# Two attentions as one run of sixteen rounds, with projections inside the rounds

### What is the reference?

```python
h = layernorm(x, ln1_s, ln1_b)
q, k, v = split(h @ w_qkv + b_qkv, 3)                  # self-attention
x = x + attention(q, k, v, ltor_mask) @ w_ao + b_ao
h = layernorm(x, ln2_s, ln2_b)
q = h @ w_q + b_q                                      # cross-attention
k, v = split(context @ w_kv + b_kv, 2)
x = x + attention(q, k, v, cross_mask) @ w_co + b_co
h = layernorm(x, ln3_s, ln3_b)                         # then the feed-forward

def attention(q, k, v, mask):                          # a head at a time
    scores = q @ k.T / sqrt(16)
    scores = scores * mask - 10000.0 * (1.0 - mask)
    return softmax(scores) @ v
```

### What was edited?

One function, `layer3_attentions`, takes the place of both calls. It runs sixteen rounds, eight for the self-attention and eight for the cross-attention, without a barrier between them. Ahead of the rounds only the keys of the first four sequences and the queries and values of the first two are projected. The projections of each further pair of sequences (256 tokens) are jobs in the steps of the rounds, and so are the norms of each pair, for the cross-attention and for the first four sequences of the feed-forward's norm. Jobs, norms, turned heads and output products share PSUM bank 7 one after another. ScalarE evicts the jobs and the norms. The output product comes 10 steps behind the round's first group, results are turned in the banks of the probabilities, and the masked scores have six buffers instead of five. GpSimd splits the weights of the cross-attention during the first three rounds and makes the low part of the normed features. The core of the diff:

```diff
-                layer3_attention(env, "sa", "ln1", "ln2", L3["L3_xattn_w_qkv"], None, "b_qkv", None,
-                                 env.free["L3_xattn_b_ao"], L3["L3_xattn_w_ao"], env.mask_self, False)
-            if until >= 6:
-                layer3_attention(env, "ca", "ln2", "ln3", L3["L3_xattn_w_q"], L3["L3_xattn_w_kv"], "b_q", "b_kv",
-                                 env.free["L3_xattn_b_co"], L3["L3_xattn_w_co"], env.mask_cross, True)
+                layer3_attentions(env, L3["L3_xattn_w_qkv"], L3["L3_xattn_w_q"], L3["L3_xattn_w_kv"],
+                                  (L3["L3_xattn_w_ao"], L3["L3_xattn_w_co"]), env.mask_self, env.mask_cross)
...
+    ROUNDS, GROUPS, PAIRS, NORMS = 2 * B, 8 * B, B, B + 2
+    PAIR = 2 * S
+    NM = 6
...
+        SB, TB, XB, DB = env.bank[0:4], env.bank[4:6], env.bank[6], env.bank[7]
...
+        results_step = {4 * r + 5: r for r in range(ROUNDS)}
+        back_step = {4 * r + 6: r for r in range(ROUNDS)}
+        heads_step = {4 * r + 8: r for r in range(ROUNDS)}
+        out_step = {4 * r + 10: r for r in range(ROUNDS)}
+        norm_step = {8 * p - 15: p for p in range(2, NORMS)}
+        job_step = {0: (QUERY, 1), 3: (VALUE, 1)}
+        for p in range(2, PAIRS):
+            job_step.update({8 * p - 11: (KEY, p), 8 * p - 9: (QUERY, p), 8 * p - 5: (VALUE, p)})
...
+        shared_before = {use[:2]: shared[i - 1] for i, use in enumerate(shared) if i >= 1}
...
+        @block.gpsimd
+        def _(pool):
...
+            for r in range(ROUNDS):
+                for j in range(TILES):
+                    add_shift(4 * r + j)
+                p, odd = (r + 4) // 2, r % 2
+                if p < NORMS and not odd:
+                    norm_rstd(p)
+                if p < NORMS and odd:
+                    h_low(p)
+                if r + 2 < ROUNDS:
+                    stage(r + 2)
+                if r == 0:
+                    add_bias(0, 4, 0)
+                if r < 3:
+                    cross_weights(r)
+                if p < PAIRS and odd:
+                    pool.wait_ge(pair_normed, 2 * (p - 1))
+                    add_bias(*seqs(p), p // 4)
...
+        @block.tensor
+        def _(pe):
...
+            def job(which, p):
+                if which != VALUE and p >= 2:
+                    wait(pe, h_lo_done, p - 1)
+                if p >= 4:
+                    pe.wait_ge(cross_lo, 3)
+                shared_bank_free(pe, "job", (which, p))
+                project(DB, which, p).then_inc(job_up, 1)
...
+            project(TB[0], KEY, 0).then_inc(first_up, 1)
+            pe.wait_ge(first_lo, 2)
+            project(TB[1], QUERY, 0).then_inc(first_up, 1)
+            project(DB, KEY, 1).then_inc(first_up, 1)
+            pe.wait_ge(wv_lo, 1)
+            project(XB, VALUE, 0).then_inc(first_up, 1)
+            scores(0)
+            for s in range(LAST_STEP + 1):
+                if s % 4 == 0 and s // 4 + 1 < ROUNDS:
+                    scores(s // 4 + 1)
...
+                if s < GROUPS:
+                    turn(s)
...
+                if 1 <= s <= GROUPS:
+                    values(s - 1)
+                if s in back_step:
+                    turn_back(back_step[s])
+                if s in heads_step:
+                    turn_heads(heads_step[s])
+                if s in out_step:
+                    out_product(out_step[s])
+                if s in norm_step:
+                    turn_norm(norm_step[s])
+                if s in job_step:
+                    job(*job_step[s])
...
+        @block.scalar
+        def _(act):
...
+            for s in range(LAST_STEP + 1):
+                if s < GROUPS:
+                    exponents(s)
+                if s in results_step:
+                    evict_results(results_step[s])
+                if 1 <= s <= GROUPS:
+                    evict_probs(s - 1)
+                if s - 1 in heads_step:
+                    evict_heads(heads_step[s - 1])
+                if s - 1 in norm_step:
+                    evict_norm(norm_step[s - 1])
+                if s - 1 in job_step:
+                    evict_job(*job_step[s - 1])
...
+        @block.vector
+        def _(dve):
...
+            def between(r, slot):
+                if slot == 1:
+                    if 2 <= r < ROUNDS + 2:
+                        normalise(r - 2)
+                    if 3 <= r < ROUNDS + 3:
+                        add_out(r - 3)
+                    if r % 2 == 0 and (r + 4) // 2 < NORMS:
+                        norm_stats((r + 4) // 2)
+                    if r % 2 == 1 and (r + 3) // 2 < NORMS:
+                        h_high((r + 3) // 2)
+                elif slot == 3:
+                    if r % 2 == 0 and (r + 4) // 2 < NORMS:
+                        norm_apply((r + 4) // 2)
...
+            for r in range(ROUNDS + 3):
+                g = 4 * r
+                on = r < ROUNDS
+                if on:
+                    apply_mask(g)
+                    apply_mask(g + 1)
+                    apply_mask(g + 2)
+                    maximum(g)
+                between(r, 0)
+                if on:
+                    apply_mask(g + 3)
+                    maximum(g + 1)
+                between(r, 1)
+                if on:
+                    maximum(g + 2)
+                between(r, 2)
+                if on:
+                    maximum(g + 3)
+                between(r, 3)
```

More of the change, by code:

```diff
@@ L1945, in layer0, with layer3_attentions @@
                                                   env.free["L0_xattn_beta"]))
-def layer3_attention(env, name, ln, next_ln, w_q, w_kv, b_q, b_kv, b_out, w_out, mask, per_sequence):
-    heads, hd = 16, HD3
+def layer3_attentions(env, w_qkv, w_q, w_kv, w_outs, mask_self, mask_cross):
+    nc = env.nc
+    HEADS, HD, TILES, ROWS, W, SHARE = 16, HD3, 4, 32, 32, 2
+    ROUNDS, GROUPS, PAIRS, NORMS = 2 * B, 8 * B, B, B + 2
+    SCALE = float(HD) ** -0.5
+    PAIR = 2 * S
+    NM = 6
     L3 = "L3_xattn_"
@@ L1953, in layer3_attention @@
         sb = env.scoped(stack)
[L1954 to L1989, removed]
@@ L1990, in layer3_attention, with parts @@
-        short_head_attention(env, name, heads, hd, heads, mask, per_sequence, True,
-                             env.head_mask16, q_all, k_all, v_all, w_out, bv, before,
-                             ahead=(env.col(L3 + next_ln + "_s"), env.col(L3 + next_ln + "_b")))
+        q_all, k_all = env.w_ff2["L2_xattn_w_fc1"], sb("at_k", [P, KC, TOK])
+        v_all = sb("at_v", [P, B, HEADS, W])
+        xn, full = sb("at_xn", [P, 2, D]), sb("at_full", [P, KC, PAIR])
+        def parts(name):
+            return sb(name + "_hi", [P, KC, D], F32R), sb(name + "_lo", [P, KC, D], F32R)
@@ new lines, in layer3_attentions @@
+        QUERY, KEY, VALUE = range(3)
+        raw = [[w_qkv[:, :, k * D:(k + 1) * D] for k in range(3)],
+               [w_q[:, :, :], w_kv[:, :, 0:D], w_kv[:, :, D:2 * D]]]
+        hi, lo = zip(*[zip(*[parts(f"at_w{layer}{k}") for k in range(3)]) for layer in range(2)])
+        masked = sb("at_masked", [P, NM, 4, S])
+        probs = sb("at_probs", [P, 4, 4, S])
+        group_mask = sb("at_group_mask", [P, SHARE])
+        keys = sb("at_keys", [P, 2, KC, SHARE, S])
+        shift_self, shift_cross = sb("at_shift_self", [P, 1, S]), sb("at_shift_cross", [P, B, S])
@@ new lines, in layer3_attentions @@
+        nmax = sb("at_nmax", [P, NM, 4])
+        probsT = sb("at_probsT", [P, 4, 4 * S])
+        results = sb("at_results", [P, 2, 4 * S])
+        rinv = sb("at_rinv", [P, 2, HEADS])
+        heads_out = sb("at_heads_out", [P, 2, D])
+        heads_outT = sb("at_heads_outT", [P, 2, KC * S])
+        stats, mv, ve, rstd = env.norm_stats
+        SB, TB, XB, DB = env.bank[0:4], env.bank[4:6], env.bank[6], env.bank[7]
+        sem = lambda s: env.sem("at_" + s)
+        first_hi, first_lo, wv_hi, wv_lo = sem("first_hi"), sem("first_lo"), sem("wv_hi"), sem("wv_lo")
@@ new lines, in layer3_attentions @@
+        cross_hi, cross_lo = sem("cross_hi"), sem("cross_lo")
+        pads_made, mask_made, shift_done = sem("pads_made"), sem("mask_made"), sem("shift_done")
+        first_up, first_act, first_dve = sem("first_up"), sem("first_act"), sem("first_dve")
+        staged, shifted, bias_added = sem("staged"), sem("shifted"), sem("bias_added")
+        scores_up = [sem(f"scores_up{j}") for j in range(TILES)]
+        masked_done, max_done, exp_done = sem("masked"), sem("max"), sem("exp")
+        turned, turned_out, pv_done = sem("turned"), sem("turned_out"), sem("pv")
@@ new lines, in layer3_attentions @@
+        results_out, turned_back, rinv_done, normed = sem("results_out"), sem("turned_back"), sem("rinv"), sem("normed")
+        heads_turned, heads_turned_out = sem("heads_turned"), sem("heads_turned_out")
+        out_up, added = sem("out_up"), sem("added")
+        stats_done, rstd_done, pair_normed = sem("stats"), sem("rstd"), sem("pair_normed")
```

(272 more changed lines are left out.)

63 lines of the change are left out of this document (added).

### What does the profiler show before the change?

One profiled execution on the slowest core, in us unless ns is written; L12 is line 12 of the kernel. 1 busy time (PEld: TensorE's weight loads), 2 busy tenths in 40 slices (PEclk: granted clock), 3 DMA queues, 4 the chain that ended last, 5 costly groups with the idle time before them and its releaser, 6 DMA issues. The chain is left out here.

```text
span 1092.4 us, 21530 instructions
## 1 busy us (share of the span) xinstructions
PE 964.2 (88%) x7045; PEld 793.8 (73%) x7045; DVE 669.8 (61%) x1758; ACT 563.0 (52%) x1582; POOL 405.6 (37%) x458
## 2 busy tenths in 40 slices
PE   6878888799999999969999999997887776777689
PEld 5745556699999899858999998985685544644468
DVE  3268887556565665674555666567945565466582
ACT  2357775355545455424455554543403986398540
POOL 2198973502221122232202222002505862486250
PEclk9879999899999999989999999998998999899989
DMA  3530002101101111101001100001300000000001
GB/s 109 85 118 1 2 2 88 35 6 40 40 11 31 35 38 38 40 1 40 11 30 39 38 10 0 0 1 61 116 1 1 1 1 1 1 1 2 1 1 39
DMA packets 30578, 30.46 MB, mean 28 GB/s; under 512 B 2955, under 2 KB 29478, under 8 KB 30502
## 3 DMA queue, kind: packets, MB, share of 16 engines
q1 hardware_dynamic: 29158, 28.34, 8.8%
q10 hardware_dynamic: 1344, 1.15, 0.3%
HBM read 28.43 MB, written 1.05 MB: 27 GB/s over the span
## 5 line engine op out<-in xcount | busy, mean ns | idle before, releaser
L1530 ACT ACTIVATE la_probs<-bank,la_nmax 128x129 f32<-128x129 f32 x256 | 92.1, 366 | 227.3 <-DVE la_nmax L1610 227.3
L1618 DVE COPY la_probsT<-bank 128x256 f32<-128x256 f32 x128 | 53.8, 421 | 156.2 <-PE bank L1423 156.2
L1313 POOL CAST la_wo_hi<-la_wo_raw 128x512 fp32r<-128x512 f32 x16 | 11.0, 685 | 348.5 <-PE bank L89 348.3
L87 PE MATMUL bank<-la_wo_hi,la_o_lo 128*128 128x256 f32 x256 | 82.5, 322 | 1.2 <-DVE x L1641 1.2
L1626 DVE TENSOR_SCALAR la_probs_n<-la_probs,la_rinv 128x129 f32<-128x129 f32 x256 | 79.9, 355 | 4.5
L1436 PE MATMUL bank<-la_probsT,la_v 128*128 128x128 f32 x512 | 79.4, 278 | 3.1 <-DVE la_o_lo L1634 2.6
L1409 PE MATMUL bank<-la_kT,la_qT 128*128 128x130 f32 x512 | 78.9, 276 | 1.9 <-ACT la_qT L1514 1.0
L87 PE MATMUL bank<-la_w_hi,ctx_lo 128*128 128x256 f32 x256 | 72.5, 283 | 1.6 <-ACT la_v L1521 1.6
L863 POOL TENSOR_TENSOR a_masked<-a_masked,a_nmax 128x512 f32<-128x512 f32 x64 | 65.3, 1042 | 19.8 <-DVE a_nmax L1058 17.9
L89 PE MATMUL bank<-la_w_hi,ctx_hi 128*128 128x256 f32 x256 | 72.3, 283 | 0.0
L88 PE MATMUL bank<-la_w_lo,ctx_hi 128*128 128x256 f32 x256 | 72.3, 282 | 0.0
(11 more groups left out here) (337 smaller groups left out, 2979.4 us busy)
## 6 DMA issues: line engine op xcount, KB each, us to landing
la_w_raw<-in_L_xattn_wq SPq DMA_DIRECT2D x16, 256.0 KB, 2.9
la_w_raw<-in_L_xattn_wk SPq DMA_DIRECT2D x16, 256.0 KB, 3.2
la_w_raw<-in_L_xattn_wv SPq DMA_DIRECT2D x16, 256.0 KB, 3.5
la_wo_raw<-in_L_xattn_wo SPq DMA_DIRECT2D x16, 256.0 KB, 2.7
L_xattn_w_fc<-in_L_xattn_w_fc SPq DMA_DIRECT2D x2, 1024.0 KB, 13.6
L_xattn_w<-in_L_xattn_w SPq DMA_DIRECT2D x2, 1024.0 KB, 9.5
ctx_tok<-in_ctx ACTq DMA_DIRECT2D x1, 1024.0 KB, 8.2
x<-in_x SPq DMA_DIRECT2D x1, 1024.0 KB, 7.5
```

The source lines that it names most:

```text
L87: pe.matmul(out, ll, rh, start=start and k == 0, stop=False)
L1530: ins = act.activation(probs[:, b % 2, h, 0:S + 1], SB[b % 2][:, h * T:h * T + S + 1], ACT.Exp, bias=nmax[:, b % 2, h:h + 1], accum_out=de ...
L1618: dve.tensor_copy(probsT[:, (b - LT) % 2, :], TB[:, 0:2 * S]).then_inc(turned_out, 1)
```

### How fast was the old version?

| | us |
|---|---|
| median of 3 executions | 1093.99 (1091.4 to 1094.56) |
| the profiled execution | 1094.12 |
| its span in the trace | 1092.4 |
| TensorE busy | 964.2 (88%) |
| VectorE busy | 669.8 (61%) |
| ScalarE busy | 563.0 (52%) |
| GpSimd busy | 405.6 (37%) |

### What was expected?

ScalarE was taken to set the pace; entry 14, long rounds 125, last rounds 27.6 and exit 15 us sum to 182 instead of 216 us, a gain of 34. Predicted 1059 us, range 1041 to 1080 us.

### Did it help?

Run time went down by 2.6%.

The changed kernel takes 1064.18 us (median of 4, 1062.96 to 1065.37) against 1093.31 us of the kernel before (median of 4): a ratio of 0.9735 with a 95% interval of 0.9716 to 0.9754, so 29 us less. Its profiled execution took 1064.11 us, with a span of 1062.4 us.

A forecast was written before the change was run, and what follows sets the result against it.

The forecast's parts named there:

- the step that carried the forecast: Around the two attention blocks: the change removes one entry and one exit and most of the first entry.
- the entry: Before the first row maximum: shrinks from 21 to an estimated 14 us, as fewer sequences are projected ahead.
- the last exit: After the last row maximum: shrinks from 20 to 15 us, norm done inside and output product five steps earlier.
- a round grow from 8.5 to 10 us for 12.5 rounds: Rounds carrying projections: 10 us each for 12.5 rounds, 125 us; the last 3.25 stay at 8.5 us, 27.6 us.
- 8.9 us of work on ScalarE: Inside a round: ScalarE's 7.5 us gain 1.4 us of results to evict, some 8.9 us.
- 9 us on TensorE: Inside a round: TensorE's 6.6 us gain 2.1 us of matmuls and some transposes, 9 us.
- today's 1 us of handing over: Inside a round of 8.5 us: about 1 us is handing over between engines, taken as unchanged.
- 152.6 were reckoned: All rounds, first to last row maximum: forecast at 152.6 us, against 66.2 + 64.7 us before.
- 0.69 us for 512 columns: ScalarE's added evictions: four results of 512 columns per pair of sequences at 0.69 us, 1.4 us a round.
- work of the busier engine plus 1 us: Round length: ScalarE sets the pace; some 8.9 to 9 us of work with today's hand-over gives 10 us.
- a lock-step on the shared PSUM bank: TensorE and ScalarE wait on one bank every step: rounds 12.5 us, kernel 1104 us; chance of slower 0.07.
- a further danger: GpSimd and VectorE get work as well and could add to the slowdown; no size given.

### Why was the prediction right, and where a term was off?

**The main cause.** The kernel became 29 us faster because 57.1 us in which the attentions of the last layer were being filled or drained went, and only 28.5 us came back in the rounds, which now carry the projections. Before, 85.2 us of the 216.1 us lay outside the stretches between first and last row maximum; after, 28.1 us of 187.5 us do. The last 1.3 us are the feed-forward behind, 57.4 us against 58.7. That a run without barrier removes the second entry and the first exit and shortens the first entry was the step that carried the forecast, and it held: the entry was put at 14 us and took 12.2, the last exit at 15 and took 15.9, the 43.6 us between the attentions went whole. This is read from the two traces. No kernel was run with the barrier and the second entry alone put back, and what the other parts of the change do inside the rounds (the output product five steps earlier, the sixth buffer of masked scores) was not measured by itself.

The page "Perfetto Trace Analysis" of the Trainium skill says, in its section "Optimization Strategy", that a kernel whose most-contended engine changes over time may be improved by interleaving its regimes. The traces agree as far as they go: in the first entry TensorE was busy 16.1 of 21.1 us and ScalarE 9.4, in the rounds ScalarE 39.5 of 45 us and TensorE 34.7, and the kernel that interleaves the two is 29 us faster. Which part of this is the interleaving and which the missing barrier was not measured.

**The rounds.** The forecast let a round grow from 8.5 to 10 us for 12.5 rounds, from 8.9 us of work on ScalarE, 9 us on TensorE and today's 1 us of handing over. This is the term that was mis-sized: a long round took 10.67 us. All rounds together took 159.4 us where 152.6 were reckoned, 6.8 us more; against that the entry and the feed-forward took 3.1 us less than reckoned and the exit 0.9 more, and 1059 became 1064. ScalarE's work came to 87.38% of 10.67 = 9.3 us where 8.9 were reckoned, in part since evictions come in pieces of 256 columns (two for a norm took 1.04 us, where 0.69 us for 512 columns was reckoned). Its waiting came to 1.35 us where 1 was taken. That 1 us had been read off the average round of 8.5 us. In the steady rounds before, of 9.35 us, ScalarE already waited 1.66 us for the value product, which stood on TensorE behind an output product and the next scores. So like for like a long round grew by 1.3 us and not by 2.1, and the wait that binds the rounds after was to be seen in the trace before. That the total came within 5 us of the forecast is in part luck, since the shorter entry and feed-forward hid almost half of what the rounds took more.

**What pays for the projections.** With the projections inside the rounds left out, the kernel took 1040.9 us and a round 8.58 us: the projections cost 23 us, and 22 of the 28.5 us that the rounds took more went with them. That a round could be had for "work of the busier engine plus 1 us" was too simple, though. The round is a chain through two engines, each of which works through its instructions in program order: 5.8 us on ScalarE from the eviction of the results to the eviction of the third group's probabilities, then 4.6 us on TensorE from the fourth group's transpose through projection, scores and the next transpose to the value product that completes the results. In these runs work cost what it added to its engine's link. Moving the projections' evictions, 9.9 us in 100, from ScalarE to VectorE gave 0.16 us a round, and ScalarE waited 10.6 us longer instead; only the rounds in which a key's eviction had stood in ScalarE's link fell, from 10.68 to 10.34 us. TensorE then waited 2.9 us in 100 for VectorE, so this run alone does not rule out ScalarE's evictions. Taking 8 of 12 matmuls out of each projection gave 1.07 us a round, where the one projection in TensorE's link saves 8 x 0.12 = 0.96 us; ScalarE was then busy 95.72 us of 100. Evicting a projection after the next exponents gave nothing: 10.2 us of wait moved from ahead of the projection to ahead of the results. Putting the next scores behind the value product gave 0.3 us a round, and both orders together 0.8 us a round and a kernel of 1056.36 us, with the same work. So part of the price, 7 to 8 us, is the order of the instructions and not the work. Of the remaining 1.3 us a round over the 8.58 us without projections it stays open what is order and what is ScalarE's own work, which then fills 94.06 us of 100.

The same page of the Trainium skill, in its section "Identifying the Most-Contended Engine", takes the engine with the highest occupancy as the bottleneck and says to optimise it first. For TensorE it sets the busy share of the matmuls aside and looks at that of the weight loads, here 63 us of 100, so as far as that share tells it points to ScalarE with 87. Relieving ScalarE by 9.9 us gave 0.16 us a round and relieving TensorE of matmuls 1.07, so for this chain through two engines the measurement speaks against the rule. The advice in the section "Optimization Strategy" of that page, to find what blocks the engine at each of its gaps, fits better, but one step was not enough: filling ScalarE's wait for the projection gave nothing, and only with the scores moved out of TensorE's stretch did it help.

**The other side.** The strongest way to a slower kernel was a lock-step on the shared PSUM bank with rounds of 12.5 us. It did not come: in 100 us of long rounds TensorE waited only 1.6 us for an eviction of that bank (0.9 us ahead of a projection and 0.7 us ahead of a norm, both for turned heads), a long round took 10.67 us, and with the projections left out and the bank still shared by heads, output products and norms it took 8.58 us. What binds TensorE and ScalarE together is the chain through results and probabilities, which use other banks; the projection takes part in it by its time on TensorE. GpSimd and VectorE, named as a further danger, are busy 75 and 70 us of 100 and end no long wait of ScalarE: in those 100 us it waited for TensorE alone.

### What carries over to other kernels?

Where a kernel runs the same pipeline several times with a barrier between, count what lies between the last and the first turn of it: here 43.6 us, larger than all that the projections cost inside the rounds. Read a round's length and its waits off the steady rounds and not off an average that holds the filling: here 9.35 us with 1.66 us of waiting against 8.5 with 1. To cost work that is put into a full pipeline, do not add it to the busiest engine's total, but look for the chain that passes from engine to engine within a round, and ask which link the new work lengthens. A wait that an engine shows may be the shadow of another engine's stretch; moved away, it comes back in front of the next thing that this stretch delivers, and only when the stretch itself is shortened does the round fall.

### What did the runs show of the hardware?

VectorE's cast of the normed features, from SBUF to SBUF, takes 0.42 us in five of its eight executions and 0.77, 0.90 and 1.18 us in the other three. The timeline of the changed kernel, VectorE and GpSimd:

```profile
861.69 2.54 POOL L2092 TENSOR_TENSOR at_masked<-at_masked,at_shift_self 128x512 f32<-128x512 f32 x2
...
863.33 1.18 DVE L2396 CAST h_hi<-at_full 128x512 fp32r<-128x512 f32 x1
...
905.05 0.42 DVE L2396 CAST h_hi<-at_full 128x512 fp32r<-128x512 f32 x1
...
905.55 1.30 POOL L2108 TENSOR_TENSOR h_lo<-at_full,h_hi 128x512 fp32r<-128x512 f32 x1 [1.60 <-DVE h_hi L2396]
```

The long one starts while GpSimd's second instruction runs and ends 0.28 us after it (864.51 against 864.23 us); the short one runs in a gap of GpSimd of 1.60 us. The page "SBUF — State Buffer" of the Trainium skill says, in its section "SBUF: two separate sides", that VectorE in a two-port mode and GpSimd take a shared pair of ports as a lock for a whole instruction. These rows agree in that the long cast ended only behind GpSimd's instruction; that this cast is in such a mode no run here shows. It was no wait of ScalarE in the long rounds.

The granted clock is 1.00 through the long rounds after; before, it was 0.95 and 0.92 between the first and last maxima of the two attentions, and 0.75 from 920 to 930 us, where TensorE had stood for over 4 us at the second entry and its matmuls of 512 columns followed one another at 0.43 us instead of 0.23. From 925 to 930 us it was 0.50, the lower of the two levels, 1.2 GHz. One entry less is one such stretch less: 11 matmuls that took 0.2 us more each, an estimate of 2.2 us of the 57.1. It is not all gain: in the last exit the granted clock was 0.89 after, where it had been 1.00.
